# Attention of a vision tower: q and k laid out by image and head for 256-wide score products, the maximum subtracted on TensorE, part of V's placing on GpSimd

## The edit

Q and k are projected in three groups of 128 columns instead of four: k of heads 0 to 7, q of heads 0 to 7, then k and q of heads 8 to 11. All of them go through `ks`, which now has two buffers in all, group 2 using that of group 0. DMAs on SyncE then place k (24 a tile, one per head and half) and q (12 a tile, of 64 partitions) into `kb` and `q`, both double buffered by tile. Scores of a slot are nine 256-wide products (three head groups, three products of parts) in place of six 512-wide and four 256-wide. The maximum is subtracted by two products with the negated identity, into the scores' PSUM, from where ScalarE takes the exponential. GpSimd makes V's second rest and places half of V. The copy of the output's last 64 columns is gone. Core of the diff:

```diff
-        q, kbA, kbB, vb = operands
-        ks = m.sb("ks", [P, 2, 2, 2, TILE], F32R)
-        vt = m.sb("vt", [P, 2, 3, D], BF16)
+        neg = m.sb("neg", [P, P], F32R)
+        one = m.sb("one", [P, 1], BF16)
+        q, kb, vb = operands
+        ks = m.sb("ks", [P, 2, 2, TILE], F32R)
+        vt = m.sb("vt", [P, 2, 2, 3, D], BF16)
         vr = m.sb("vr", [P, 2, 2, D], F32)
-        mx = m.sb("mx", [P, NH], F32)
-        es = m.sb("es", [P, SC], F32)
+        mx = m.sb("mx", [P, NH], F32R)
...
-        def placed(unit, count):
-
-            return 16 * 16 * count - (16 * HBN if unit == 0 else 0)
-
-        def value_of(t, u, j):
+        def placed(t, u):
+
+            return (t - u) * 8 * (2 * NH + 12) - (16 * (2 * HBN + 4) if u == 0 and not at_start(t) else 0)
+
+        def by_image(w):
+
+            return w.rearrange("p (s i n) -> p i s n", i=2, n=TOK)
+
+        def value_of(t, j):
 
             if j == 0 and not (isinstance(t, int) and not 1 <= t < NT):
-                return t, u, 1
+                return t, 1
             if j == 2 and not (isinstance(t, int) and t >= NT - 1):
-                return t + 1, 1 - u, 0
+                return t + 1, 0
             return None
+
+        def value_before(t, j):
+
+            return value_of(t, j - 1) if j % 2 else None
...
-        def place_values(eng, copy, t, u, v, par, sem):
-
+        def await_values(eng, t, v):
 
             eng.wait_ge(s_vc, 2 * t + v + 1)
             need(eng, s_pv, BLK * (t - 1))
+
+        def place_values(copy, t, u, v, i, par, sem):
+
+            src = vt[TOK * i:TOK * i + TOK, v].rearrange("p b t (h c d) -> p (b t) h c d", c=2, d=DH)[:, :, :, par]
+            dst = vb[TOK * par:TOK * par + TOK, u, i, 6 * v:6 * v + 6, :, DH * par:DH * par + DH]
+            copy(dst, src).then_inc(sem, 1)
+
+        def place_k(eng, u, b, first, count, sem):
+            for h in range(first, first + count):
+                g, hh, r = h // 4, h % 4, DH * (h - first)
+                for i in range(2):
+                    eng.dma_start(kb[TOK * i + DH * hh:TOK * i + DH * hh + DH, u, g, :, hh].bitcast(F32),
+                                  ks[r:r + DH, b, :, 2 * P * i:2 * P * i + 2 * P].bitcast(F32)).then_inc(sem, 16)
+
+        def place_q(eng, u, b, g, r, sem):
             for i in range(2):
-                src = vt[TOK * i:TOK * i + TOK].rearrange("p b t (h c d) -> p (b t) h c d", c=2, d=DH)[:, :, :, par]
-                dst = vb[TOK * par:TOK * par + TOK, u, i, 6 * v:6 * v + 6, :, DH * par:DH * par + DH]
-                copy(dst, src).then_inc(sem, 1)
-
-        def place_b(eng, u, unit, sem, halves=(0, 1)):
-            for hd in range(HBN):
-                for k in halves:
-                    r = slice(FB * k + DH * hd, FB * k + DH * hd + DH)
-                    eng.dma_start(kbB[r, unit, :, hd, :].bitcast(F32),
-                                  ks[r, u, 1, :, 2 * P * unit:2 * P * unit + 2 * P].bitcast(F32)).then_inc(sem, 16)
+                for k in range(2):
+                    eng.dma_start(by_image(q[TOK * i:TOK * i + TOK, u, g, k].bitcast(F32))[:, i],
+                                  ks[r:r + TOK, b, k, 2 * P * i:2 * P * i + 2 * P].rearrange("p (s n) -> p s n", n=TOK).bitcast(F32)
+                                  ).then_inc(sem, 16)
...
-                def place(t, u, unit):
-
-                    read, made = BLK * (t - 1) + 2 * unit + 2, 4 * t + 2
-                    first = isinstance(t, int) and t == 0
+                def place(t, u):
+
+                    read, made = BLK * (t - 1), 3 * t
                     if not isinstance(t, int):
-                        read, made = sp.snap(read), sp.snap(made)
+                        read = sp.snap(read)
                     need(sp, s_sc, read)
-                    sp.wait_ge(s_qkl, 1 if first else made)
-                    for hd in range(HA):
-                        r = slice(DH * hd, DH * hd + DH)
-                        sp.dma_start(kbA[r, unit, :, hd, :].bitcast(F32),
-                                     ks[r, u, 0, :, 2 * P * unit:2 * P * unit + 2 * P].bitcast(F32)).then_inc(s_kb[unit], 16)
-                    if first:
-                        sp.wait_ge(s_qkl, made)
-                    place_b(sp, u, unit, s_kb[unit], (0,) if first and unit == 0 else (0, 1))
+                    for j in range(3):
+                        sp.wait_ge(s_qkl, sp.snap(made + j + 1) if not isinstance(t, int) else made + j + 1)
+                        if j == 0:
+                            place_k(sp, u, 0, 0, HA, s_kb[u])
+                        if j == 1:
+                            place_q(sp, u, 1, 0, 0, s_kb[u])
+                            place_q(sp, u, 1, 1, TOK, s_kb[u])
+                        if j == 2 and not (isinstance(t, int) and t == 0):
+                            place_k(sp, u, 0, HA, HBN, s_kb[u])
+                            place_q(sp, u, 0, 2, TOK, s_kb[u])
...
+                def second_rest(t, v):
+                    pool.wait_ge(s_vb2, 2 * t + v + 1)
+                    nc.gpsimd.tensor_tensor(vr[:, 1], vr[:, 0], vt[:, v, :, 1], ALU.subtract).then_inc(s_vr2, 1)
+
+                def same(i):
+                    ones = one[TOK * i:TOK * i + TOK].unsqueeze(2).unsqueeze(3).broadcast_to([TOK, 6, HP, DH])
+                    return lambda dst, src: nc.gpsimd.tensor_tensor(dst, src, ones, ALU.mult)
+
+                def place_own(n, t, u, v, i):
+                    if i == 1 and n is not None:
+                        need(pool, s_el, n + 1 if not (isinstance(n, int) and n >= LASTS) else LASTS)
+                    if i == 1 and n is None:
+                        pool.wait_ge(s_vr2, v + 1)
+                    place_values(same(i), t, u, v, i, i, s_vpp)
...
+                        await_values(pool, *value_before(t, j))
                     if not (isinstance(t, int) and t >= NT):
                         pool.wait_ge(s_eh, n + 1)
                         need(pool, s_t, n - 1)
                         nc.gpsimd.tensor_tensor(el[:, j % 2], ee[:, j % 2], eh[:, j % 2], ALU.subtract).then_inc(s_el, 1)
+                    if value_of(t, j):
+                        second_rest(*value_of(t, j))
+                    if value_before(t, j):
+                        tv, v = value_before(t, j)
+                        for i in range(2):
+                            place_own(n, tv, u if v else 1 - u, v, i)
...
-                    act.wait_ge(s_qk, 4 * t + j + 1)
-                    b = cols[:, j:j + 1]
-                    if j < 2:
-
-                        for unit in range(2):
-                            need(act, s_kb[unit], placed(unit, t - 1))
-                        nc.scalar.activation(ks[:, u, j, 0], projected(t, j)[:], ACT.Identity, bias=b).then_inc(s_qkh, 1)
+                    act.wait_ge(s_qk, 3 * t + j + 1)
+
+                    if j == 2:
+                        act.wait_ge(s_kb[u], placed(t, u) + 16 * (2 * HA + 8))
                     else:
-                        need(act, s_sc, BLK * (t - 1))
-                        dst = q[:, u, 2 * (j - 2)].rearrange("p (s n) -> p s n", n=P)[:, :, 0:TOK]
-                        src = projected(t, j)[:].rearrange("p (s n) -> p s n", n=TOK)
-                        nc.scalar.activation(dst, src, ACT.Identity, bias=b).then_inc(s_qkh, 1)
-
-                def value_first(t, u, v):
+                        need(act, s_kb[1 - u], 0 if at_start(t) else placed(t + 1, 1 - u))
+                        if isinstance(t, int) and t == 1:
+                            act.wait_ge(s_kp, 16 * (2 * HBN + 4))
+                    nc.scalar.activation(ks[:, j % 2, 0], projected(t, j)[:], ACT.Identity, bias=cols[:, j:j + 1]).then_inc(s_qkh, 1)
...
-                        nc.scalar.activation(ee[:, j % 2], es[:], ACT.Exp, scale=DH ** -0.5).then_inc(s_ex, 1)
+                        nc.scalar.activation(ee[:, j % 2], sc[:, 0:SC], ACT.Exp, scale=DH ** -0.5).then_inc(s_ex, 1)
...
-                        nc.scalar.copy(o[:, D:], o[:, FA:D]).then_inc(s_dup, 1)
...
-                    dve.wait_ge(s_qkh, 4 * t + j + 1)
-                    b = cols[:, j:j + 1]
-                    if j < 2:
-                        if j == 0:
-                            for unit in range(2):
-                                need(dve, s_kb[unit], placed(unit, t - 1))
-                        nc.vector.scalar_tensor_tensor(out=ks[:, u, j, 1], in0=projected(t, j)[:], scalar=b,
-                                                       in1=ks[:, u, j, 0].bitcast(F32), op0=ALU.add,
-                                                       op1=ALU.subtract).then_inc(s_qkl, 1)
-                        return
-
-                    r = slice(0, P) if j == 2 else slice(FB, P)
-                    view = lambda k: q[r, u, k].rearrange("p (s n) -> p s n", n=P)[:, :, 0:TOK]
-                    src = projected(t, j)[r].rearrange("p (s n) -> p s n", n=TOK)
-                    hi, lo = (view(0), view(1)) if j == 2 else (view(2), view(2))
```

(140 more changed lines are left out.)

122 lines of the change are left out of this document (60 added, 62 removed).

## What the kernel has to compute

```python
def sparse_attn(y):            # first attention stage; the second is the same over 64 tokens
    nW = N // WIN              # N = 64, WIN = 64: one window per image
    qkv = (y @ qkv_w + qkv_b).reshape(B, nW, WIN, 3, NH, dh)
    q, k, v = (qkv[:, :, :, 0], qkv[:, :, :, 1], qkv[:, :, :, 2])
    scores = jnp.einsum('bwqhd,bwkhd->bwhqk', q, k) * dh ** (-0.5)
    a = jax.nn.softmax(scores, axis=-1)
    o = jnp.einsum('bwhqk,bwkhd->bwqhd', a, v).reshape(B, N, D)
    return o @ proj_w + proj_b
...
h = _L0_tok_ref(x, ...)        # patches, feed-forward, sparse_attn, feed-forward
h = _layernorm(h + _L0_attn_ref(h, ...), axis=-1)
h = _layernorm(h + _L0_ffn_ref(h, ...), axis=-1)
```

## The kernel as it stood

| what | value |
|---|---|
| median of 3 runs | 1199.81 us |
| span of the profiled execution | 1202.5 us |
| PE busy | 972.0 us (81%) |
| DVE busy | 807.7 us (67%) |
| ACT busy | 543.6 us (45%) |
| POOL busy | 289.7 us (24%) |
| first and last row maximum (64 in all, both attention stages) | 290.2 and 956.9 us |
| starts of consecutive 512-wide score products | 505.39, 505.62, 505.85, 506.07 us |
| starts of consecutive 256-wide score products | 506.75, 506.87, 506.98, 507.10 us |
| last start of a score product to the start of the row maximum behind it | 507.10 to 507.42 us |

### Its profile

One profiled execution on the slowest core, in us unless ns is written; L12 is line 12 of the kernel. 1 busy time (PEld: TensorE's weight loads), 2 busy tenths in 40 slices (PEclk: granted clock), 3 DMA queues, 4 the chain that ended last, 5 costly groups with the idle time before them and its releaser, 6 DMA issues. The chain is left out here.

```text
span 1202.5 us, 23279 instructions
## 1 busy us (share of the span) xinstructions
PE 972.0 (81%) x7418; PEld 835.7 (69%) x7418; DVE 807.7 (67%) x1842; ACT 543.6 (45%) x932; POOL 289.7 (24%) x291
## 2 busy tenths in 40 slices
PE   5893699957888888765999849898899743899993
PEld 5883588846777777644888638787778643798883
DVE  4995655534788888843566537998899742577773
ACT  3331333325666666533333346555555412644550
POOL 2343500001222222210122103333333320033332
PEclk9897799987999999977999979999999855999997
DMA  6443232225344443205466253433332103755641
GB/s 245 164 177 108 80 106 101 96 94 150 91 115 117 114 113 89 83 28 172 152 242 229 112 178 74 116 89 97 98 98 70 48 19 133 263 201 200 232 163 29
DMA packets 75284, 152.88 MB, mean 127 GB/s; under 512 B 15168, under 2 KB 41088, under 8 KB 71616
## 3 DMA queue, kind: packets, MB, share of 16 engines
q1 hardware_dynamic: 64000, 119.34, 31.8%
q0 software_dynamic: 10880, 32.32, 7.5%
q10 hardware_dynamic: 320, 0.20, 0.1%
HBM read 94.47 MB, written 40.85 MB: 113 GB/s over the span
## 5 line engine op out<-in xcount | busy, mean ns | idle before, releaser
L803 POOL TENSOR_TENSOR at_el<-at_ee,at_eh 128x768 f16<-128x768 f32 x64 | 105.8, 1653 | 321.7 <-ACT at_eh L890 321.7
L501 ACT ACTIVATE ff_g<-ff_hid,ff_bias 128x512 f32<-128x512 f32 x96 | 65.7, 689 | 155.1 <-PE ff_hid L78 155.1
L539 DVE CAST ff_gh<-ff_g 128x512 fp32r<-128x512 f32 x96 | 57.7, 601 | 96.4 <-ACT ff_g L501 95.9
L1151 PE MATMUL at_po<-vb,at_et 128*128 128x68 bf16 x1920 | 71.8, 195 | 43.2 <-DVE at_ot L993 34.0
L1151 PEld LDWEIGHTS at_po<-vb,at_et 128*128 128x128 f16 x1920 | 65.7, 98 | 50.7 <-issue 50.0
L887 ACT ACTIVATE at_ee<-at_es 128x768 f32<-128x768 f32 x64 | 54.2, 846 | 96.3 <-DVE at_es L1002 95.9
L566 PE MATMUL ff_acc<-ff_gh,ff_wh 128*128 128x512 f32 x192 | 77.1, 401 | 6.1 <-DVE ff_gl L541 6.1
L568 PE MATMUL ff_acc<-ff_gl,ff_wh 128*128 128x512 f32 x192 | 76.5, 399 | 0.0
L567 PE MATMUL ff_acc<-ff_gh,ff_wl 128*128 128x512 f32 x192 | 76.0, 396 | 0.0
L323 PE MATMUL pe_emb<-pe_wh,pe_xh 128*128 128x192 f32 x192 | 56.7, 295 | 20.4 <-DVE pe_wl L301 14.6
L984 DVE TENSOR_REDUCE at_mx<-at_sc 128x12 f32<-128x768 f32 x64 | 61.2, 957 | 15.2 <-PE at_sc L1100 14.1
(11 more groups left out here) (277 smaller groups left out, 3067.6 us busy)
## 6 DMA issues: line engine op xcount, KB each, us to landing
mo_w<-expert_first SPq DMA_DIRECT2D x10, 1539.0 KB, 6.2
mo_w<-expert_second SPq DMA_DIRECT2D x10, 1248.0 KB, 8.5
pe_raw<-patches SPq DMA_DIRECT2D x8, 1536.0 KB, 6.6
ff_x<-x SPq DMA_DIRECT2D x16, 768.0 KB, 4.9
at_res<-x SPq DMA_DIRECT2D x16, 768.0 KB, 5.4
kbA<-at_ks SPq DMA_DIRECT2D x256, 32.0 KB, 2.0
kbB<-at_ks SPq DMA_DIRECT2D x248, 32.0 KB, 2.0
x<-pe_out POOLq DMA_DIRECT2D x8, 768.0 KB, 3.9
```

Source lines behind the costliest of these rows:

```text
L501: nc.scalar.activation(g[:, n % HB], hid[n % HB][:], ACT.Gelu_apprx_tanh, bias=bias[:, f:f + 1]).then_inc(s_g, 1)
L803: nc.gpsimd.tensor_tensor(el[:, j % 2], ee[:, j % 2], eh[:, j % 2], ALU.subtract).then_inc(s_el, 1)
L1151: last = nc.tensor.matmul(o_, et[:, j % 2, e, P * hp:P * hp + P], vb[:, uu, :, 3 * jj + v, hp], start=k == 0, stop=k == len(terms) - 1)
```

## Measured

The edit cost 10.0% of the run time.

The kernel after took 1318.63 us (median of 4 runs, 1316.2 to 1322.86) beside 1198.28 us (1196.42 to 1202.27) for the kernel before: a ratio of 1.0998, 95% interval 1.0962 to 1.1034. Slower was the right side; the time lies 14 us above the range and 47 above the sum.

What follows compares the result with a forecast made beforehand. The prediction took the loop of placing q and k, 36 DMAs a tile on SyncE, to set the tile's period: 1200 + 50 (tiles) + 32 (starts) - 10 (last tiles) = 1272, likeliest 1270 us, range 1225 to 1305 us.

Steps and rivals of the forecast that it cites:

- the right side: Whole kernel: slower by over 0.5%, chance 0.84.
- The failed step: Attention tiles: placing loop of about 32.5 us a tile against 28.9, seven periods in each of two stages, +50 us.
- The last term: End of the placing loop: the next tile's group 0 leaves VectorE about 5.5 us behind the start of its scores.
- The last tile: Last tile of each attention stage: with nothing to place, it gains about 5 us, -10 in all.
- The start: First tile of each stage: scores wait for two rounds of placing, about 16 us more a stage, +32 in all.
- The compute side: Attention slots: less work on TensorE and VectorE alone would bring a slot from some 7.2 us to about 6.
- the 0.95 us subtraction: VectorE in the attention slots: loses this subtraction and more, while subtracting on TensorE gives back some 0.35 us.
- the forecast's other branch: SyncE's issues much quicker than 0.63 us, loop closing within four shorter slots: about 1140 us; faster by over 0.5%, chance 0.12.

## Review

### Why the forecast had the side and the cause right and the size too small

**The main cause.** The change makes the placing of q and k (their copy, by DMA, to the partitions where the scores read them) a loop that is longer than the tile's own work. SyncE issues 36 transfers for each tile of four slots, one after the other. In the turn that starts at 418.21 us the first 24 take 16.8 us; ScalarE and VectorE may cast the third group of q and k only when they have landed, since it reuses the first group's buffer (3.05 us); its 12 transfers take another 8.6; the next tile's scores wait for all 36, and the next first group comes only behind those scores (8.1). That turn took 36.6 us. From the first row maximum of a tile to that of the next it took on average 34.9 us in the first stage and 35.3 in the second (seven tiles each; 310.8 to 555.1 us and 802.9 to 1050.2 us). In the kernel before it was 29.2 and 30.5 (290.2 to 494.3 us and 719.0 to 932.3 us). With the 36 transfers of every tile but the first of each stage left out, and all scores taken from that first tile's q and k, the kernel took 1197 us (one run) instead of 1319, and the two stages 63 and 59 us less.

**The account.** From first to last row maximum the compute side, freed of transfers, needs 203.7 and 211.9 us where the kernel before took 224.4 and 237.9: at best 47 us were to be won (at best, because a kernel that places nothing is also rid of whatever the transfers cost beside the loop). The loop puts 122 us on top, the later starts of the two stages 41, and behind the last maximum 3 are saved: 41 + 122 - 47 - 3 = 113, against 114 us between the two profiled spans (1316.5 and 1202.5).

**The failed step: a tile was to get 3.6 us longer, and got 5.3 longer.** The forecast added 50 us for seven tiles in each of two stages, from a loop of 32.5 us against 28.9 before. The seven tiles in fact took 40.2 and 34.0 us more, together 74: a tile 35.1 us against 29.8. The 28.9 came from one pair of placings in the first stage; the tiles of the second are longer. The loop was mis-sized in two terms. Said, and the mean of ten turns (the four from 312.81 and the six from 805.10 us, 35.6 us a turn): 16 transfers of k with the handover to q 10.1 and 10.9; 8 of q 5.0 and 5.7; landing and the casts of the third group 3.0 and 3.1; 12 more transfers 7.6 and 8.1; from the last issue's end to the next first group 6.9 and 7.8.

The 36 issues are 2 us longer than said, and not because 0.63 us was wrong: nearly every transfer holds the queue for 0.59 to 0.68 us, but in most turns a few hold it for longer, up to 1.8 us. In the turn at 418.21 it is the eighth of k, 1.67 us from 422.80, behind a 768 KB store that GpSimd had issued at 421.24. Others, such as one of q of 1.47 us at 443.86, have no such store near, and what lengthens them was not tried.

The last term depends on TensorE's clock. It was taken from the kernel before, where TensorE ran at its full granted clock (1.00, the 2.4 GHz level). In the turn at 312.81 the next tile's scores, at 341.46 us, still ran at 1.00 (341 to 344 us), and the term took 6.6 us. In the turn at 380.73 TensorE stood still 7.0 us ahead of the fourth slot and 2.8 us ahead of the next tile, and came back at 0.53 and 0.59 (401 to 405 us and 411 to 414 us, near the 1.2 GHz level), with score products 0.21 us apart instead of 0.12. From the first score product to the subtraction of the maximum, which stands behind the projection, it then took 4.0 us (411.75 to 415.76) instead of 2.55 (341.46 to 344.01), and the term 8.1.

**The last tile gained nothing: -10 said, +1 measured.** The forecast let the last tile of each stage, with nothing left to place, end 5 us sooner. From its first row maximum to its last it took 22.6 and 23.3 us, against 20.3 and 24.6 in the kernel before. The forecast's terms against the profiles are thus +50 and +74 for the tiles, +32 and +41 for the starts, -10 and +1 for the last tiles, and nothing and -3 behind the last maximum. The measured ones add up to the 114 us between the spans. The medians are 120 us apart, because the profiled execution of the kernel before was some 4 us above its median (1202.5 against 1198.3) and that of the kernel after 2 below (1316.5 against 1318.6).

**The start was right in kind: 16 us a stage said, 20.6 and 20.8 measured.** The first tile goes through both rounds of placing with nothing to hide them: ScalarE waited 16.4 us for q's transfers before the third group. With a third buffer, so that the second round need not wait for the first, the first maxima came 13.5 and 14.5 us sooner. The remaining 6 to 7 us a stage have no run of their own.

**The shared buffer costs 53 us of the 120, q's transfers in the same queue another 26.** With a third buffer for the third group the kernel took 1266.0 us, 53 less: 23.5 us within the two stages' slots (256.2 and 257.8 us) and 28 at their starts. It is still 5.5% slower than before: 36 issues in one queue and one wait behind them are 33.8 us. With q's 12 transfers on GpSimd's queue besides, the kernel took 1239.7 us, and its first stage fell to 218.3 us, under the 224.4 of the kernel before, with the same bytes moved. So the count of issues in one queue, and not the bytes, binds there. The second stage stayed at 264.2 us, where GpSimd's issues held up an operation of the normalization and, behind it, the third group's cast. The Trainium skill, DMA: Bandwidth & Descriptors, section Specifications, gives about 0.6 us as the first-byte latency of a DMA issued from SyncE or ScalarE and 1 us from GpSimd. No run here shows the time to the first byte. What the trace shows is another quantity of nearly the same size: SyncE's queue is held for about 0.63 us by each transfer, whether of 32, 64 or 768 KB, and GpSimd's by 0.62 (eight of q in 4.95 us).

**The compute side gave less than the forecast had it: a slot fell from 7.24 to 6.57 us, not to 6.** In the second stage it fell from 7.67 to 6.84 us (both with nothing placed behind the first tile). The forecast's own terms for TensorE are 0.8 us of scores and 0.28 of a projection, less 0.35 for the subtraction, some 0.7 a slot, close to the 0.67 and 0.83 measured; the 1.2 it took from a slot has no term for the rest. It also counted the 0.95 us subtraction that leaves VectorE. TensorE had little to wait for there: in the kernel before it was busy 52.5 of 60 us in the first stage (VectorE 50.9) and 53.9 in the second (VectorE 53.9). What that part of the change is worth by itself has no run. By these slots the forecast's other branch, 1140 us with a loop short enough to hide, was out of reach too: the 47 us that they save would have left about 1153 us (an estimate: 1200 less 47).

**GpSimd's part of V is not the cause.** With V's second rest and all its placing back on VectorE the kernel took 1311.2 us, 7 less than 1318.6. But that part does not unload VectorE either: beside GpSimd's work, VectorE's copies take 1.10 us each (median) instead of 0.31, so that half of the copies cost more than all of them did. The Trainium skill, SBUF — State Buffer, section Who interferes with whom, says that VectorE in a two-port mode and GpSimd contend for a shared pair of ports: whichever issues first has it for its whole instruction, and the other is blocked. By that rule, the trace agrees in the sign and in the size: the slow copy (1.10 us) is about as long as GpSimd's own (1.15), and the copy that started at 409.70 us, 0.24 us behind GpSimd's, ended at 410.84, 0.17 us behind it. Whether the copies ran in a two-port mode no row shows.

### What to carry to other kernels

Before a layout is made by many small transfers, count the issues on one queue and draw the loop they stand in. Here 36 x 0.63 us, 22.7 us, would have fitted into a tile of 28.9 us; what did not fit were the two landings, the casts and the next tile's scores and projection behind them, 11.2 us more in the turn that was read, and 2.7 us of issues above 0.63 each. A buffer shared by two rounds of transfers puts a landing into that loop. It also stops what stands behind the waiting cast in ScalarE's program, here the exponential, for which TensorE stood still 7 us. An in-order engine that is given transfers to issue needs room for them ahead of each operation that others wait for, not only on average.

### What the runs showed of the hardware

- SyncE's queue is held about 0.63 us a transfer, alike for 16 partitions and 32 KB and for 64 partitions and 64 KB in rows of 256 B (5.11 us for eight of k, 5.28 for eight of q); landing is 2.0 and 2.1 us. Single issues were longer, up to 1.8 us (1.78 us for one of q at 407.68 us).
- VectorE's bf16 copies of 64x576 take 0.31 us alone and 1.10 us (median) beside GpSimd's operations.
- After 7 us of idling, TensorE's granted clock was 0.53 over the next 4 us, and 256-wide products started 0.21 us apart instead of 0.12. After a gap of 2.55 us (at 341.46 us) it was 1.00.
